# Router variance of a post-norm decoder layer: from the query product's covariance column instead of a second pass over the normed rows

## What was changed

The deviation of the router's rows is taken from raw quantities. With h the 64 centred router columns before the division by s, and b the centred bias, the variance of h / s + b is (var(h) + s * 2 mean(h b) + s^2 mean(b^2)) / s^2. The middle mean is linear in the features, so it becomes one more column of units and unit_bias, which composite_columns fills once in the period of pair 1; the query product and zu are now 193 columns wide. keep_query takes the statistics of h beside those of the row; row_moments makes the rest ("bracket"); row_deviations takes both square roots in a row, the second with one column per tile, as its scale differs by tile; hidden_shifted adds s * b to h without a division. The separate hidden_deviations and its table loads go.

The order of the last periods changes too: tiles 0 to 7 are transposed in the period of pair 14, tiles 8 to 11 early in that of pair 15 with their Gelu right behind the one of tiles 0 to 7, and logits, maxima and places are taken in the parts (0, 8), (8, 12) and (12, 16) instead of halves. keep_query of pair 13 moves ahead of the last copy of turned exponentials, and the last transpose of a weighted sum (turn_hq) ahead of the query product of pair 14.

```diff
         zero = sb("zero", [P, P])
-        units = sb("units", [P, 4, P + R1])
+        units = sb("units", [P, 4, NU])
         projection_area = units[:, :, :].rearrange("p k n -> p (k n)")
...
         projT = sb("projT", [P, M])
-        zu = sb("zu", [P, PAIRS, P + R1])
+        zu = sb("zu", [P, PAIRS, NU])
         feature_area = zu[:, :, :].rearrange("p t n -> p (t n)")
...
         bqv_cols = sb("bqv_cols", [P, P])
-        unit_bias = sb("unit_bias", [P, P + R1])
+        unit_bias = sb("unit_bias", [P, NU])
         unit_mean = sb("unit_mean", [P, 2])
...
         OUT_CONSTS = [(woT[:, :], a["woT"]), (bo_b[:, :], a["L0_attn_bo"].partition_broadcast(P))]
+        LOGITS = [(0, 8, 0), (8, 12, 1), (12, PAIRS, 4)]
         LATE = [
...
                 act.wait_ge(c_moments, n + 1)
-                act.activation(rstd[:, first:end], mv[:, first:end, 1], ACT.Sqrt, bias=eps5[:, :]).then_inc(c_deviation, 1)
-
-            def hidden_deviations(n):
-                first, end = FINISHED[n]
+                act.activation(root[:, first:end], mv[:, first:end, 1], ACT.Sqrt, bias=eps5[:, :]).then_inc(c_deviation, 1)
+
+                act.wait_ge(c_deviation, n + 1)
                 act.wait_ge(r_moments, n + 1)
-                act.activation(rstat[:, first:end], mv[:, first:end, 1], ACT.Sqrt, bias=eps6[:, :]).then_inc(r_deviation, 1)
+                for t in range(first, end):
+                    last = act.activation(rstat[:, t:t + 1], root[:, t:t + 1], ACT.Sqrt, bias=bracket[:, t:t + 1],
+                                          scale=covariance[:, t])
+                last.then_inc(r_deviation, 1)
...
                 if p in (7, 11):
-                    hidden_deviations(p // 4 - 1)
-                    ready_table(ACT.Exp)
                     x2_rows(p // 4 - 1)
...
             gelu(1, 0, 0, 4)
-            hidden_deviations(2)
+            gelu(2, 1, 4, 6)
             row_deviations(3)
...
             hq_turned(PAIRS - 1)
-            hidden_deviations(3)
             x2_rows(2)
...
             row_deviations(4)
-            hidden_deviations(4)
-            gelu(2, 1, 4, 6)
             gelu(3, 5, 6, 7)
...
             def query(c, psP, parts, first, last):
+                if c == 0:
+                    pe.wait_ge(m_columns, 1)
                 features = (xnT[:, c], hqT[:, c], x3[:, c], x4[:, c % 4])
...
                 turn_exp(p, 1)
+                if p == PAIRS - 2:
+                    pe.wait_ge(b_ctx_even, 3 * PAIRS)
+                    turn_hidden(2, 0, 0, 4)
                 if p >= 1:
...
             turn_hq(p - 1)
+            pe.wait_ge(b_ctx_odd, 3 * PAIRS)
+            turn_hidden(3, 1, 4, 6)
             query_rows(p - 2, 0, 1, 2, 3)
-            turn_hidden(2, 0, 0, 4)
             turn_exp(p, 2)
...
             logits(1, 0, 0, 4).then_inc(r_logits, 1)
+            turn_hq(p)
             pe.wait_ge(h_heads_kept, p // 2 + 1)
-            query(p - 1, PS[:, 3, 0:P + R1], (0, 1, 2), 0, 3)
-            turn_hq(p)
-            query(p - 1, PS[:, 3, 0:P + R1], (3,), 0, 3)
-            query(p, PS[:, 2, 0:P + R1], (0, 3, 1, 2), 0, 2)
-            turn_hidden(3, 1, 4, 6)
+            query(p - 1, PS[:, 3, 0:NU], (0, 1, 2, 3), 0, 3)
+            query(p, PS[:, 2, 0:NU], (0, 3, 1, 2), 0, 2)
+            logits(2, 1, 4, 6).then_inc(r_logits, 1)
             turn_hidden(4, 5, 6, 7)
...
             pe.wait_ge(c_kept, p - 1)
-            logits(2, 4, 4, 6)
             logits(3, 4, 6, 7)
...
                 dve.wait_ge(c_kept, c + 1)
-                dve.bn_stats(st[:, c], x2[:, c]).then_inc(c_stats, 1)
+                dve.bn_stats(st[:, c], x2[:, c])
+                dve.bn_stats(hst[:, c], hidden[:, c]).then_inc(c_stats, 1)
...
                 first, end = FINISHED[n]
+                part = slice(first, end)
                 dve.wait_ge(c_stats, end)
                 moments(first, end).then_inc(c_moments, 1)
-
-            def hidden_stats(n):
+                dve.wait_ge(c_moments, n + 1)
+                link(dve.tensor_scalar(bracket[:, part], mv[:, part, 1], 1e-5, bias_variance[:, :], ALU.add, ALU.mult))
+                for t in range(first, end):
+                    last = dve.bn_aggr(hmv[:, t], hst[:, t])
+                link(last)
+                dve.tensor_tensor(bracket[:, part], bracket[:, part], hmv[:, part, 1], ALU.add).then_inc(r_moments, 1)
+
+            def hidden_shifted(n):
                 first, end = FINISHED[n]
-                part = slice(first, end)
-                if n == 0:
-                    dve.wait_ge(m_units_centred, 2)
-                h = hidden[:, part]
                 dve.wait_ge(c_deviation, n + 1)
-                dve.reciprocal(rstd[:, part], rstd[:, part]).then_inc(c_inverse, 1)
-                dve.wait_ge(c_inverse, n + 1)
-                link(dve.tensor_tensor(h, h, rstd[:, part].unsqueeze(2).broadcast_to([P, end - first, R1]), ALU.mult))
-                link(dve.tensor_tensor(h, h, br1_b[:, :].unsqueeze(1).broadcast_to([P, end - first, R1]), ALU.add))
+                dve.reciprocal(rstd[:, first:end], root[:, first:end]).then_inc(c_inverse, 1)
                 for t in range(first, end):
-                    last = dve.bn_stats(st[:, t], hidden[:, t])
+                    last = dve.scalar_tensor_tensor(out=hidden[:, t], in0=br1_b[:, :], scalar=root[:, t:t + 1],
+                                                    in1=hidden[:, t], op0=ALU.mult, op1=ALU.add)
                 link(last)
-                moments(first, end).then_inc(r_moments, 1)
...
                 link(dve.tensor_scalar(earlier[:, :, :], earlier[:, :, :], float(P), None, ALU.mult))
+
+            def composite_columns():
+                dve.wait_ge(m_kept, 5)
+                dve.wait_ge(m_units_centred, 2)
+                dve.wait_ge(b_row_term, 5)
+                for k in range(5):
+                    rows = units[:, k] if k < 4 else unit_bias
+                    link(dve.scalar_tensor_tensor(out=term_products[:, 0:R1], in0=rows[:, P:P + R1], scalar=2.0 / R1,
+                                                  in1=br1_b[:, :], op0=ALU.mult, op1=ALU.mult,
+                                                  accum_out=rows[:, P + R1:NU]))
+                link(dve.scalar_tensor_tensor(out=term_products[:, 0:R1], in0=br1_b[:, :], scalar=1.0 / R1, in1=br1_b[:, :],
+                                              op0=ALU.mult, op1=ALU.mult, accum_out=bias_variance[:, :]))
+                dve.tensor_scalar(bias_variance[:, :], bias_variance[:, :], 1e-6, None, ALU.add).then_inc(m_columns, 1)
+                dve.wait_ge(m_columns, 1)
...
                     row_moments(p // 4 - 1)
+                if p == 1:
+                    composite_columns()
                 if p in (6, 10, 14):
-                    hidden_stats(p // 4 - 1)
-                if p in (7, 11):
+                    hidden_shifted(p // 4 - 1)
                     hidden_normed(p // 4 - 1)
...
             def logits(i):
-                part = slice(i * PAIRS // 2, (i + 1) * PAIRS // 2)
+                first, end, bank = LOGITS[i]
                 dve.wait_ge(r_logits, i + 1)
-                link(dve.tensor_tensor(lg[:, part], PS[:, 4 * i, i * P // 2:(i + 1) * P // 2].rearrange("p (t e) -> p t e", e=E),
-                                       br2_b[:, :].unsqueeze(1).broadcast_to([P, PAIRS // 2, E]), ALU.add))
-                for t in range(i * PAIRS // 2, (i + 1) * PAIRS // 2):
+                link(dve.tensor_tensor(lg[:, first:end], PS[:, bank, first * E:end * E].rearrange("p (t e) -> p t e", e=E),
+                                       br2_b[:, :].unsqueeze(1).broadcast_to([P, end - first, E]), ALU.add))
+                for t in range(first, end):
                     last = dve.max(top[:, t], lg[:, t])
...
-            def places(i):
-                for t in range(i * PAIRS // 2, (i + 1) * PAIRS // 2):
+            def places(first, end):
+                for t in range(first, end):
                     last = dve.max_index(topi[:, t], top[:, t], lg[:, t])
...
             batch_maxima(p // 2)
+            keep_query(p - 2, psP)
             turned_exp(p, 2)
+            row_moments(3)
             inverse_sum(p)
-            keep_query(p - 2, psP)
-            row_moments(3)
             weight_cols(p // 2)
             keep_heads(p // 2)
-            hidden_normed(2)
-            hidden_stats(3)
+            hidden_shifted(3)
+            hidden_normed(3)
             logits(0)
-            hidden_normed(3)
-            keep_query(p - 1, PS[:, 3, 0:P + R1])
-            places(0)
-            keep_query(p, PS[:, 2, 0:P + R1])
+            keep_query(p - 1, PS[:, 3, 0:NU])
+            places(0, 4)
+            keep_query(p, PS[:, 2, 0:NU])
             row_moments(4)
-            hidden_stats(4)
+            hidden_shifted(4)
             hidden_normed(4)
-
+            places(4, 8)
             logits(1)
+            places(8, 12)
+
+            logits(2)
```

(24 more changed lines are left out.)

## The program it belongs to

```python
x = layernorm(x + attn(x))              # 16 heads, random features, no softmax
x = layernorm(x + xattn(x, ctx_1024))   # below
x = layernorm(x + ffn(x))               # below

# xattn: similarities of every row with 1500 context rows, softmax, weighted sum
feats = concat([x, hq_hat, x * hq_hat, x * hc_hat])       # 4 x 128 columns
hcq = feats @ W_qv + b_qv

# ffn: router, then the two best of 8 experts for every row
h = x @ Wr1 + br1                                         # 64 columns
h = (h - mean(h)) * rsqrt(var(h) + 1e-6) * ln_scale + ln_bias
logits = gelu(h) @ Wr2 + br2                              # 8 columns
p, e = top_k(softmax(logits), 2)
out = sum over the two experts of  p * ((x1 * gelu(x2)) @ W2[e] + b2[e])
```

## The kernel as it stood

| | |
|---|---|
| time, median of three runs | 439.6 us |
| time of the profiled execution | 439.39 us |
| span of its trace | 437.7 us |
| mean granted TensorE clock, share of 2.4 GHz | 0.94 |
| busy: TensorE matmul, VectorE, ScalarE, GpSimd | 382.3, 304.2, 254.5, 134.4 us |
| the chain that ended last, by engine | TensorE 75%, VectorE 12%, ScalarE 3%, GpSimd 3%, issue 3%, DMA 2% |

### Profiler output for the unedited kernel

One profiled execution on the slowest core, in us unless ns is written; L12 is line 12 of the kernel. 1 busy time (PEld: TensorE's weight loads), 2 busy tenths in 40 slices (PEclk: granted clock), 3 DMA queues, 4 the chain that ended last, 5 costly groups with the idle time before them and its releaser, 6 DMA issues.

```text
span 437.7 us, 10594 instructions
## 1 busy us (share of the span) xinstructions
PE 382.3 (87%) x3317; PEld 312.2 (71%) x3318; DVE 304.2 (70%) x1004; ACT 254.5 (58%) x653; POOL 134.4 (31%) x204
## 2 busy tenths in 40 slices
PE   8999999989999999999999999921399999999900
PEld 4556666676688888888888887810399999999800
DVE  3899999856765555765576556659457777777725
ACT  3555556645555454885588547663167776666605
POOL 5333321110011111111111101106737777777310
PEclk9999999999999999999999999955589999999965
DMA  5999750000445454545455806022111111112042
GB/s 126 209 247 223 244 213 1 0 1 3 114 108 149 127 139 119 145 111 144 124 140 143 220 8 193 0 70 27 25 34 36 52 49 40 49 44 51 25 145 107
DMA packets 31059, 43.86 MB, mean 100 GB/s; under 512 B 12290, under 2 KB 23685, under 8 KB 31012
## 3 DMA queue, kind: packets, MB, share of 16 engines
q1 hardware_dynamic: 28628, 38.92, 34.1%
q0 software_dynamic: 2240, 4.28, 3.9%
q10 hardware_dynamic: 144, 0.07, 0.1%
HBM read 38.41 MB, written 5.16 MB: 100 GB/s over the span
## 4 chain that ended last, share of the span: by engine, by line
PE 75%; DVE 12%; issue 3%; ACT 3%; POOL 3%; DMA 2%; SPq 0%; DVEq 0%; ACTq 0%; POOLq 0%
PE PS L1310 15%; PE PS L1113 10%; PE PS L1054 9%; PE PS L1084 9%; PE PS L1320 7%; PE PS L1068 5%; PE PS L1144 5%; PE PS L1029 4%; DVE mx L1399 2%; PE PS L985 2%; POOL turned L645 2%; DVE phi L1410 1%; DMA wide<-expert_rows 1%; PE PS L1020 1%; PE PS L996 1%
## 5 line engine op out<-in xcount | busy, mean ns | idle before, releaser
L1310 PE MATMUL PS<-xgT,arena 128*128 128x128 f32 x560 | 70.7, 281 | 0.0
L1310 PEld LDWEIGHTS PS<-xgT,arena 128*128 128x128 f32 x560 | 67.8, 198 | 0.0
L800 ACT ACTIVATE mid<-PS,nm 128x500 f32<-128x500 f32 x48 | 31.9, 674 | 45.5 <-DVE nm L1531 45.5
L1054 PE MATMUL PS<-ident,arena 125*128 125x125 f32 x384 | 51.4, 275 | 1.5 <-DVE turned L1518 0.8
L601 POOL TENSOR_TENSOR rm_all<-rs,nm 128x1 f32<-128x1 f32 x16 | 3.7, 231 | 154.4 <-DVE nm L1531 154.4
L1084 PEld LDWEIGHTS PS<-arena,mid 125*64 125x64 f32 x768 | 42.9, 137 | 8.4 <-issue 8.3
L924 ACT ACTIVATE turned<-PS,b1c 128x128 f32<-128x128 f32 x140 | 39.9, 368 | 11.7 <-PE PS L1310 11.4
L1054 PEld LDWEIGHTS PS<-ident,arena 125*128 125x128 f32 x384 | 41.2, 140 | 7.0 <-issue 3.4
L1747 DVE SCALAR_TENSOR_TENSOR turned<-PS,b1c,turned 128x128 f32<-128x128 f32 x140 | 39.3, 343 | 9.2 <-ACT turned L924 5.2
L1084 PE MATMUL PS<-arena,mid 125*64 125x128 f32 x768 | 45.2, 273 | 0.0
L1113 PE MATMUL PS<-turned,xw 128*64 128x500 f32 x192 | 43.8, 590 | 1.0 <-issue 1.0
(11 more groups left out here) (235 smaller groups left out, 721.4 us busy)
## 6 DMA issues: line engine op xcount, KB each, us to landing
arena<-in_ctx SPq DMA_DIRECT2D x32, 672.0 KB
w1s<-in_L_ffn_W SPq DMA_DIRECT2D x8, 512.0 KB, 8.3
arena<-in_ctx SPq DMA_DIRECT2D x32, 78.0 KB
arena<-in_L_ffn_W SPq DMA_DIRECT2D x8, 256.0 KB, 4.9
x_rows<-zu SPq DMA_DIRECT2D x8, 224.0 KB
wide<-expert_rows SPq DMA_DIRECT2D x4, 320.0 KB, 5.3
wide<-in_x SPq DMA_DIRECT2D x2, 448.0 KB
out<-wide SPq DMA_DIRECT2D x3, 256.0 KB, 2.0
```

Source lines behind the costliest of these rows:

```text
L1054: last = pe.transpose(psC[:, g % 2, c * JP:(c + 1) * JP], cx[0:JP, k, g // 3, (g % 3) * CG + c], ident[0:JP, 0:JP])
L1310: last = pe.matmul(PS[:, 1 + 2 * u + half, c * P:(c + 1) * P], w1t[:, u, half * F + c * P:half * F + (c + 1) * P], xgT[:, u], start=True, ...
```

## A guess before measuring

TensorE was taken to bound the cross attention, and one serial chain the kernel behind the last query product. Savings of 1.1, 1.3 and 0.9 us made 3.3: 439.6 - 3.3 + 0.5 gave 436.8 us, between 434.8 and 439.3.

## On the chip

Change in run time: -0.38%.

The changed kernel took 437.11 us (median of 15 runs, 436.19 to 437.78) beside 438.74 us of the kernel before (15 runs in the same turns, 437.58 to 440.39). The ratio is 0.9962 with a 95% interval of 0.9948 to 0.9977: 1.6 us faster, a gain of 0.4%, where 2.8 us had been forecast; the time lies inside the forecast range. The profiled execution took 437.11 us with a span of 435.4 us.

A forecast was written before the change was run, and what follows sets the result against it.

The forecast's parts named there:

- TensorE bounds the loop, VectorE and ScalarE have idle time: Cross attention, 130 to 200 us: TensorE busy all 70.00 us, VectorE 42.65, ScalarE 44.54; added work costs only where TensorE is held up.
- 0.5 us of lost time: Cost counted for sixteen more statistics, about 1.8 us of new VectorE columns in the second pair's period, and the one-column roots.
- the strongest way to the other side: 193-column rows slow query products and additions, or late exponentials and new columns stall TensorE over 1 us each: 441 us.
- Rows of 193 columns, more statistics, late exponentials: Loop costs: wider rows might slow query products and additions; idle VectorE should hide statistics; late exponentials might stall TensorE over 1 us.
- the 0.74 us that ScalarE had spare in the period of pair 10: ScalarE's only spare time in pair 10's period, where the one-column roots come ahead of the exponentials.
- From the last moments to the table load of Gelu: Serial chain behind the last query product: bias and second variance replaced by three VectorE operations and two one-column roots, 1.1 us saved.
- Two pairs instead of four behind the table load: Behind the Gelu table load, only tiles 12 to 15 are left for Gelu and logits: 1.3 us less.
- Four tiles instead of eight for maxima and places: Behind the last logits, only tiles 12 to 15 need maxima and places: half of 0.66 and 1.11, 0.9 us.

## Afterwards

### Why the prediction was right in its direction and wrong in two terms

The main cause of the measured gain is the new order of the last periods, with the new variance in place; the main cause of its being small is the work of making the new columns. With the variance alone and the old order the kernel took 441.63 us beside 438.56, and 439.90 beside 438.16 once the weight columns of the last pairs were made ahead of the new moments; with both it took 437.11 beside 438.74. The last two of these kernels have the same variance and differ in the order alone: the ratio to the kernel before falls from 1.0036 to 0.9962, 3.2 us, of which their traces show 2.55 between the similarities of pair 15 and the one-hot rows of the experts. The order without the new variance was not run, so how much of it the old variance would have allowed is open. The traces give a reason why it would not have allowed all: for tiles 8 to 11 the second root came at 277.81, behind the Gelu of tiles 0 to 7 (275.72) and a table load, and with the new variance it comes at 268.11, so that the Gelu of tiles 8 to 11 can follow that of tiles 0 to 7 ahead of this load. Tiles 0 to 7 were normed by the period of pair 11 in the old kernel too. With the columns filled with constants by GpSimd instead of computed by VectorE it took 435.53 us: 3 us under the kernel before, of which the computed columns take back some 1.3 (0.0029 of the ratio).

Point by point:

- **TensorE bounds the loop, VectorE and ScalarE have idle time: right, and misused.** The forecast set about 1.8 us of columns on VectorE, the one-column roots and sixteen more statistics against 0.5 us of lost time; idle VectorE was to hide the statistics, and the columns were compared with no gap. This is the cost that was mis-sized: it measured 1.45 us, of which the columns are 1.29 us. A stall of over 1 us had been named as the strongest way to the other side, for the columns and for late exponentials alike; it came true for the columns alone. VectorE was busy for 42.65 of 70 us over a long stretch, but ahead of the one copy that the columns delay it had been idle for 0.42 us. The columns took 1.76 us, and 1.76 less 0.42 is 1.34 us, close to the 1.29 that TensorE lost. The row with the 0.42 us was in the trace before; the share over 70 us hid it. The same seven operations put into the old kernel cost 1.6 us (0.8 to 2.4 by its interval) and 1.27 us in the trace between the similarities of pairs 2 and 3.
- **The time lost there is not given back.** TensorE is busy for 69.96 of the 70 us from 130 to 200 us, and the shift grows by another 0.15 us up to pair 15.
- **Rows of 193 columns, more statistics, late exponentials: small.** All three together cost 0.17 us from pair 0 to pair 15 in the run with the columns set to constants. The forecast feared the 0.74 us that ScalarE had spare in the period of pair 10; the roots overran it, the exponentials started 0.40 us later, and TensorE went on without a stop.
- **From the last moments to the table load of Gelu: right in kind, too large.** The forecast was 1.1 us less; it is 0.69 (2.19 to 1.50). Three VectorE operations from 286.04 to 286.75 stand between the moments and the second root, and the two one-column roots take 0.66 us where one root of two columns took 0.30. The Trainium skill, "ScalarE: Activation LUTs", section "What ACT_TABLE_LOAD costs", gives an activation 186 ns plus its elements and about 93 ns for each operand that is a pointer to one value per partition, with some 93 ns of overlap between neighbours; a root with such a scale and such a bias is then near 0.28 us in a row of them, and four near 1.21 us, an estimate from that page. The trace agrees: four of them took 1.22 us. Their number, not their size, is the price.
- **Two pairs instead of four behind the table load: right.** Forecast 1.3 us, measured 1.06. The four matmuls still take 0.92 us, as the granted clock falls to 1.2 GHz about then (0.88 of full from 288 to 290 us, 0.50 from 290 to 292), after TensorE had stood idle for 3.14 us; at the full clock eight such matmuls took 1.00 us.
- **Four tiles instead of eight for maxima and places: right.** Forecast 0.9 us, measured 0.85 (2.26 to 1.41).
- **Not foreseen: 0.57 us between the similarities of pair 15 and the last moments.** In the old order VectorE searched eight places (1.09 us) ahead of taking in the last query product; in the new one it searches four (0.55 us). With the new variance in the old order, weight columns first, this stretch took 18.63 us, and in the changed kernel 17.99, so it is the order that shortens it.

So from the similarities of pair 15 to the one-hot rows the change gave 3.2 us, near the 3.3 of the forecast, but by another split: 0.41 us too little from the shorter chain to the second root and 0.57 that the forecast had not counted, which is luck. The loop ahead of it lost 1.45 us instead of 0.5. That 437.11 us lies so near the forecast 436.8 is luck in part as well: the sum started from 439.6 us, the median of three runs, and the fifteen runs beside the changed kernel gave 438.74, from which the forecast gain of 2.8 would have made 435.9. The rest of the way, from the one-hot rows to the end, is the same work: 144.0 us in the profiled execution before and 143.6 after.

### What to carry to other kernels

Work that is put on an engine with idle time is priced by the gap at its own place: read the idle time before the next instruction that the bounding engine waits for, and take that from the work's duration. What is left (here 1.34 us) is what the bounding engine may lose (here 1.29 us), and where it is busy throughout, as here, nothing later gives it back. A reformulation that shortens a chain by a few small operations may be worth less than the order that can go with it, here the work of twelve tiles instead of eight done before the last wait. Where a late table load or root separates two groups of rows, leave as few rows as possible behind it, and keep new small operations off the way to what TensorE waits for next.

### What the runs showed of the hardware that was not expected

The clock of TensorE fell in the middle of the last pair's matmuls in one kernel, that with the new variance in the old order: behind a wait of 0.65 us its granted clock was 1.2 GHz (0.50 of full from 282 to 284 us), and six query matmuls took 2.12 us instead of 1.07; in the kernel without that wait it was 1.00 of full, and they took 1.08.

At the start of the experts the clock came back at different points: before, it was 0.50 of full up to 320 us and 0.87 from 320 to 322; in the changed kernel 0.50 up to 316 us and 0.79 from 316 to 318. The first two tiles' products in the chain of the kernel before, and of the changed one:

```profile
315.45 3.41 PE PS L1310 x16
318.87 0.21 PE PS L1300
319.08 2.53 PE PS L1310 x16
```

```profile
313.60 3.40 PE PS L1319 x16
317.00 0.11 PE PS L1309
317.11 1.79 PE PS L1319 x16
```

The second tile took 2.53 us before and 1.79 after; without the computed columns it took 2.08. The two profiled spans differ by 2.3 us where the medians differ by 1.6: 0.20 lie ahead of the first similarities, 1.72 between them and the one-hot rows, and 0.38 behind, where this tile stands. The Trainium skill, "TensorE: Matmul & The Clock Gate", section "Part 1: The HAM clock gate", says that the number of matmuls run at the low clock changes from run to run of one kernel. The runs agree in kind: over 21 runs of the kernel before the mean granted clock lay between 0.940 and 0.944; where in the kernel they differed, one profile of it does not show.

A switch of ScalarE's table cost no more than the load: the root before it ends at 287.50, the load runs from 287.52 to 288.80, and Gelu starts at 288.82. The Trainium skill, "ScalarE: Activation LUTs", section "What ACT_TABLE_LOAD costs", sets 1283 ns for the load, which agrees with the 1.28 us here, and about 1380 ns of draining beside it, of which this chain shows nothing: from the end of the root to the start of Gelu it is 1.32 us. The four loads that the change takes out of the periods of pairs 7 and 11 saved nothing either, as TensorE bounds them: from the similarities of pair 7 to those of pair 9 it is 22.78 us before and 22.81 after, and from pair 11 to pair 13 the same.
